# A transformer layer on eight cores: 64 of the weight chunks summed in the latents' stage, the output stage's sums moved behind its root on five buffers, and two reorderings in the feed-forward stage

**Profiler page.** The page is one execution under the profiler, slowest core; times in us unless marked ns, Lnnn a source line. Parts: engine busy times, 40 slices in busy tenths (PEclk is TensorE's granted clock), DMA queues, the critical chain, the costliest instruction groups (busy, mean ns, idle before and its releaser), DMA issues.

```text
span 3275.2 us, 47450 instructions; the slowest of 8 cores (3222.6 to 3275.2 us)
## 1 busy us (share of the span) xinstructions
PE 2801.9 (86%) x15810; PEld 1346.8 (41%) x15810; DVE 1748.1 (53%) x2840; ACT 1547.6 (47%) x2082; POOL 310.6 (9%) x391
## 2 busy tenths in 40 slices
PE   4878988888876677659889887999999999999998
PEld 2444544444433333323333333444444444444444
DVE  4647777676553332346666665442266667763231
ACT  1226666665542433336666664443345555554332
POOL 0022221222110000000000000011100000000111
PEclk9989999999888888879999998999999999999999
DMA  9428999998998777767777777787675555566675
GB/s 219 120 42 168 186 177 171 161 175 163 178 170 158 215 221 204 225 202 231 237 234 225 228 235 153 221 243 210 175 194 160 162 164 164 158 167 183 194 213 146
DMA packets 440588, 610.13 MB, mean 186 GB/s; under 512 B 318208, under 2 KB 318208, under 8 KB 432928
## 3 DMA queue, kind: packets, MB, share of 16 engines
q1 hardware_dynamic: 411584, 500.83, 59.6%
q0 software_dynamic: 28768, 106.28, 14.0%
HBM read 513.44 MB, written 37.75 MB: 168 GB/s over the span
## 4 chain that ended last, share of the span: by engine, by line
PE 24%; ACT 11%; DVE 9%; issue 5%; DVEq 4%; DMA 3%; ACTq 0%; POOL 0%; SPq 0%; POOLq 0%
PE ps L1616 18%; ACT stg L1313 8%; PE ps L1583 6%; DMA stg<-w_p 3%; DVE wreg L1404 3%; DVEq L1520 2%; DVE V L1436 2%; DVEq L1511 2%; DVE ps L1441 1%; ACT ga L1347 1%; DVE ps L1445 1%; DVE U L1429 1%; ACT sg L1341 0%; ACT U L1323 0%; DVE wreg L1408 0%
## 5 line engine op out<-in xcount | busy, mean ns | idle before, releaser
L1313 ACT ACTIVATE stg<-stg,cst,tcol 128x1024 int32<-128x1024 f32 x528 | 633.9, 1235 | 386.4 <-DMA stg<-w_p 384.3
L1404 DVE TENSOR_SCALAR wreg<-stg 128x1024 f16<-128x1024 int32 x528 | 360.9, 692 | 707.4 <-ACT stg L1313 651.8
L1583 PE MATMUL ps<-BBh,wreg 128*128 128x512 f16 x2816 | 641.4, 380 | 26.9 <-ACT ps L1328 15.7
L1583 PE MATMUL ps<-tb,wreg 128*128 128x512 f16 x2112 | 501.4, 388 | 108.5 <-DVE ps L1445 96.2
L1583 PEld LDWEIGHTS ps<-BBh,wreg 128*128 128x128 f16 x2816 | 275.5, 98 | 363.0 <-issue 34.7
L1616 PE MATMUL ps<-wreg,h_lo 128*128 128x512 f16 x1792 | 388.1, 379 | 0.0
L1583 PEld LDWEIGHTS ps<-tb,wreg 128*128 128x128 f16 x2112 | 204.8, 99 | 390.1 <-issue 169.4
L726 ACT ACTIVATE gb<-gb 128x1024 f32<-128x1024 f32 x180 | 191.0, 1061 | 246.0 <-DMA gb<-w_p 245.7
L794 ACT ACTIVATE P<-ps,stat 128x1024 bf16<-128x1024 f32 x128 | 142.6, 1114 | 254.1 <-DVE stat L1007 254.1
L1616 PEld LDWEIGHTS ps<-wreg,h_lo 128*128 128x128 f16 x1792 | 175.4, 98 | 211.4
L701 PE MATMUL ps<-wo,ot 128*128 128x512 bf16 x1024 | 241.2, 396 | 0.0
(11 more groups left out here) (120 smaller groups left out, 3213.6 us busy)
## 6 DMA issues: line engine op xcount, KB each, us to landing
stg<-w_p SPq DMA_DIRECT2D x528, 512.0 KB, 6.1
gb<-w_p SPq DMA_DIRECT2D x180, 512.0 KB, 5.3
ga<-w_p POOLq DMA_DIRECT2D x84, 512.0 KB, 5.8
xs<-x SPq DMA_DIRECT2D x16, 1024.0 KB, 6.4
xo<-x SPq DMA_DIRECT2D x16, 1024.0 KB, 10.7
x_new<-xo SPq DMA_DIRECT2D x16, 1024.0 KB, 7.5
xsl<-x_new POOLq DMA_DIRECT2D x64, 256.0 KB, 15.3
y<-xsl POOLq DMA_DIRECT2D x64, 256.0 KB, 3.6
```

What stands on the lines that cost most here:

```text
L1313: e.activation(stgi[J % NSTG], stg[J % NSTG][:, :], AF.Relu, bias=cst[:, 2:3], scale=tcol[:, m:m + 1]).then_inc(s_rnd, 1)
L1404: e.tensor_scalar(dst, stgi[J % NSTG], 2.0, -1.0, op0=OP.min, op1=OP.add).then_inc(s_wq, 1)
L1583: ins = e.matmul(o, w[:, kc * 128:(kc + 1) * 128], x[:, :, kc * 128:(kc + 1) * 128], start=(fresh and kc == 0), stop=(kc == 7), skip_group ...
```

**Old kernel.**

| | us |
|---|---|
| median of the runs shown (3264.97 and 3355.24) | 3310.1 |
| the profiled execution's own time | 3277.09 |
| its span on the slowest core (core 3) | 3275.2 |
| spans of all 8 cores | 3222.6 to 3275.2 |

**Task.**

```python
x = x + attn(layernorm(x))      # 16 heads, causal; q and kv through 512-wide latents,
                                # each with an rmsnorm, and a rotated part of 64 columns
def quantize(w):
    gamma = mean(abs(w))        # over the whole matrix
    return clip(round(w / (gamma + 1e-8)), -1, 1)
h = sigmoid(xn @ quantize(w1).T) * (xn @ quantize(w2).T)    # xn = layernorm(x)
x = x + h @ quantize(w3).T      # w1, w2: 5632 x 2048, w3: 2048 x 5632
```

**Modification.**

1. **Latents.** ACT's loop issues, at the start of t = 1 to 16, four chunk loads on its own DMA queue (into `gb0`, `gb1` and the two buffers `gl`, which lie where `epr1` and `opr1` are used later), and sums these four at the end of the same t: 64 chunks.
2. **Attention.** One chunk in every odd step instead of six steps in eight: 60 instead of 90. SP issues the load four steps ahead instead of two.
3. **Output.** Four chunks per tile instead of six (60 instead of 90), summed behind the root instead of before it, through five buffers: three in the place of the `PT` buffers, and `gb0` and `gb1`. GpSimd loads them instead of SP.
4. **FFN.** With 184 chunks done early, 80 instead of 84 are left for the first pass. ACT rounds the fourth half of a unit ahead of `v5copy` instead of behind it; DVE forms S1 and S3 (`bsum13`) behind `c22` and `u3` instead of before them; GpSimd waits for the eighth `rnd` before the spill (and so before its first chunk load too).

```diff
+LAT_TILES = range(1, 17)
+LAT_PER_TILE = 4
+N_LAT = LAT_PER_TILE * len(LAT_TILES)
+ATT_STEPS = [s for s in range(120) if s % 2]
+OUT_PER_TILE = 4
+N_EARLY = N_LAT + N_ATT + N_OUT
+N_OB = 5
...
@@ scalar: new helpers, and the latents' loop
+            def lat_load(k):
+                if k >= 4:
+                    e.wait_ge(s_gla, k - 3)
+                e.dma_start(gl[k % 4][:, :], chunk_src(k)
+                            ).then_inc(s_gl[k % 4], 16)
+            def lat_absum(k):
+                e.wait_ge(s_gl[k % 4], 16 * (k // 4 + 1))
+                e.activation(gl[k % 4][:, :], gl[k % 4][:, :], AF.Abs,
+                             accum_out=gpart[:, k:k + 1]).then_inc(s_gla, 1)
...
             for t in range(NT + 2):
+                if t in LAT_TILES:
+                    for k in range(LAT_PER_TILE):
+                        lat_load(LAT_PER_TILE * (t - 1) + k)
                 if t + 1 < NT:
                     lnsqrt(t + 1)
...
                 if t < NT:
                     xevac(t)
-                for c in LAT_ABS.get(t, []):
-                    absum(c)
+                if t in LAT_TILES:
+                    for k in range(LAT_PER_TILE):
+                        lat_absum(LAT_PER_TILE * (t - 1) + k)
@@ scalar: output stage
-                for c in chunks[:3]:
-                    absum(c)
                 if n >= 1:
                     ln_evac(n - 1)
-                for c in chunks[3:]:
-                    absum(c)
                 e.wait_ge(s_ob, n + 1)
...
                              bias=cst[:, 0:1]).then_inc(s_os, 1)
+                if n < 15:
+                    for k in range(OUT_PER_TILE):
+                        out_absum(OUT_PER_TILE * n + k)
@@ gpsimd, behind the last load of w_o
+            for k in range(N_OUT):
+                if k >= N_OB:
+                    e.wait_ge(s_goa, k - N_OB + 1)
+                elif k < 3:
+                    e.wait_ge(s_pv, NS)
+                else:
+                    e.wait_ge(s_ga, N_ATT)
+                e.dma_start(ob[k % N_OB][:, :], chunk_src(C_OUT + k)
+                            ).then_inc(s_go[k % N_OB], 16)
@@ FFN, gpsimd
         def _(e):
+            e.wait_ge(s_rnd, 8)
             for i in range(2):
                 e.dma_start(xt1_hbm.ap()[i, :, :],
@@ FFN, scalar
-                    rnd(J)
-                    rnd(J + 1)
-                    rnd(J + 2)
+                    for k in range(4):
+                        rnd(J + k)
                     v5copy(p, u)
-                    rnd(J + 3)
@@ FFN, vector
-                    if nxt:
-                        bsum13(u + 1)
                     c22(p, u)
                     u3(u)
                     if nxt:
+                        bsum13(u + 1)
                         e.drain()
                         bsum2(u + 1)
```

More of the change, by code:

```diff
@@ L30 @@
 CHUNKS = [(m, r, h) for m in range(3) for r in range(HC) for h in range(2)]
-ABS_OUT = 6
-_CACHE = {}
-def _chunk_schedule():
-    c = 0
-    lat, att, out = {}, {}, {}
-    for s in range(NS):
-        if s < 120 and s % 8 not in (0, 4):
-            att[s] = [c]
-            c += 1
-    for n in range(15):
-        out[n] = list(range(c, c + ABS_OUT))
-        c += ABS_OUT
-    return lat, att, out, c
-LAT_ABS, ATT_ABS, OUT_ABS, N_EARLY = _chunk_schedule()
+LAT_TILES = range(1, 17)
+LAT_PER_TILE = 4
+N_LAT = LAT_PER_TILE * len(LAT_TILES)
+ATT_STEPS = [s for s in range(120) if s % 2]
+N_ATT = len(ATT_STEPS)
+OUT_PER_TILE = 4
+N_OUT = OUT_PER_TILE * 15
+C_ATT = N_LAT
+C_OUT = N_LAT + N_ATT
+N_EARLY = N_LAT + N_ATT + N_OUT
+N_OB = 5
+_CACHE = {}
 def _ffn_chunks():
@@ L189, in build @@
     P = [P0, P1, P2]
-    PT = [sb(f"PT{i}", PW, BF16)[0] for i in range(3)]
+    PT0, pt_at = sb("PT0", PW, BF16)
+    PT = [PT0] + [sb(f"PT{i}", PW, BF16)[0] for i in range(1, 3)]
     assert place[0] <= nc.sbuf_usable_end, place[0]
@@ L214, in build @@
     ot = [sb(f"ot{i}", 2048, BF16, at=wh_at + 4096 * i)[0] for i in range(3)]
+    gl = [sb(f"gl{i}", 1024, F32, at=eo_at[2 + i])[0] for i in range(2)]
+    gl = [gb[0], gb[1], gl[0], gl[1]]
+    ob = [sb(f"ob{i}", 1024, F32, at=pt_at + 4096 * i)[0] for i in range(3)]
+    ob = ob + [gb[0], gb[1]]
     lo = [sb("lo0", 2048, F16, at=p2_at)[0], sb("lo1", 2048, F16, at=p_at)[0]]
@@ L251, in build @@
     s_ga = sem("ga")
+    s_gl = [sem(f"gl{i}") for i in range(4)]
+    s_gla = sem("gla")
+    s_go = [sem(f"go{i}") for i in range(N_OB)]
+    s_goa = sem("goa")
     s_sa, s_sd2 = sem("slot_act"), sem("slot_dve")
@@ L309, in _ @@
             ltrans(NT - 1)
-            for c in ATT_ABS.get(0, []) + ATT_ABS.get(1, []):
-                gload(c)
+            gload(0)
+            gload(1)
             def xoload(n):
@@ L328, in _ @@
                     P[s % 3][:, :]).then_inc(s_pt[s % 3], 16)
-                for c in ATT_ABS.get(s + 2, []):
-                    gload(c)
+                if s + 4 in ATT_STEPS:
+                    gload(ATT_STEPS.index(s + 4))
                 if s == 122:
@@ L804, in _ @@
                     evac(_a_slot(h, i), 6)
-                for c in ATT_ABS.get(s, []):
-                    absum(c)
+                if s in ATT_STEPS:
+                    att_absum(ATT_STEPS.index(s))
             def ln_evac(n):
@@ L815, in _ @@
             for n in range(NT):
-                chunks = OUT_ABS.get(n, [])
                 if 1 <= n and n + 1 < NT:
```

30 lines of the change are left out of this document (16 added, 14 removed).

**Estimate beforehand.** Limits differed by stage: load round trips in output, nearly full DMA in attention, PE in steady latents, PE waiting for DVE's `u3` in the FFN. From 3277.1 us, 75 - 35 - 105 - 12 - 76 - 36 = -189 gave 3088, range 3025 to 3190.

**After the run.** Change in run time: -6.5%.

| | us |
|---|---|
| after, median | 3060.8 |
| before, measured beside it | 3276.8 |
| ratio, with its 95% interval | 0.9354 [0.9327, 0.938] |
| forecast | 3088 (3025 to 3190) |

The change makes the kernel 6.5% faster. The profiled execution of after took 3058.6 us with a span of 3057.0, against 3277.1 and 3275.2 before.

A forecast was written before the change was run, and what follows sets the result against it.

The forecast's parts named there:

- Output, -105: Output stage: with the root freed from sums and five buffers, tiles fall from 24.6 to 16.5 us, bound by PE; 105 us less.
- Latents, +75: Latents' stage: ACT waits for four loads before issuing the next, so tiles take 14 us instead of 9.3; 75 us more.
- First pass, -76: FFN's first pass: both moves shorten the `u3` loop below PE's 12.1 us, so units take 12.2 us; 76 us less.
- second, -36: FFN's second pass: the same two moves bring units from 13.03 to 12.2 us; 36 us less.
- Start of the FFN, -12: Start of the FFN: with the spill delayed, the first weights land sooner; 12 us less, bounds -20 and +10.
- this wait goes: Start of the FFN: PE's 12.3 us wait for the first sums vanishes with the spill behind the eighth `rnd`.
- Attention, -35: Attention: 30 chunks fewer, with eleven later heads losing two chunks each at 1.75 us; 35 us less, bounds 10 and 66.
- rival 1: Whole kernel: memory rate is the ceiling everywhere, output tiles stay at 19.5 us; 3270 us, no change; 8%.
- Rival 2: FFN: something else holds the loop, such as `v5copy` behind four roundings; first pass -20, second 0; 3180 us; 12%.
- rival 3: Latents: PE's waits lower its clock, costing 4 us more on each of 11 tiles; 3132 us; 12%.
- Rival 5: Latents: loads land after 20.4 us twice in a turn, tiles take 33 us; slower, 3359 us; 3%.
- Rival 4: Latents near pure transfer cost, with attention at -55; 3029 us; 14%.

The follow-up runs named there:

- e3: Changed kernel with the output stage's four sums ahead of the root again, still on five buffers; 3071.0 us in its profiled execution, output 230.4 us between transposes of `lo`.
- e4: Changed kernel with two buffers in the output stage instead of five, sums behind the root; 3094.0 us in its profiled execution, output 262.8 us.
- e5: Changed kernel with the output stage's four sums ahead of the root and on two buffers; 3103.9 us in its profiled execution, output 270.7 us.
- E1: Changed kernel without the latents' 64 chunk loads and sums; 3018.3 us, ratio 0.9219 to before, latents 251.4 us.
- e2: Changed kernel with each latents' load issued right behind a sum, three ahead, instead of four together at the turn's start; 3073.3 us, ratio 0.9435, latents 320.9 us.
- e6: Kernel before with only the FFN's fourth rounding moved ahead of `v5copy`; ratio 0.9679, first pass 519.6 us, second 521.2 us.
- E9: Changed kernel with GpSimd's first three FFN chunk loads ahead of its wait for the eighth rounding and the spill; ratio 0.9353, second `V` after 36.5 us.
- E10: Changed kernel with all attention loads, but ACT's sums there reading 8 of 1024 columns; 3047.6 us, ratio 0.9343, attention 751.5 us.

**Why the prediction was right, and where it wasn't.**

The total, 3088 forecast and 3061 measured, lies inside the range; its 27 us of error are the sum of larger ones of both signs.

- **Output, -105: right for the tiles, and short for the stage.** The tile takes 15.6 us (16.5 forecast), PE is what is late next, DMA just hides four chunks at 262 GB/s, and the tiles gained 105.7 us. Another 15.7 came ahead of them, in the first tile, to which the forecast gave no term: there the root no longer waits for sums whose chunks have not landed. The step "the root waits for no sum any more" explains this part. For the tiles behind it holds only with two buffers: e3 shows that with five the order is worth nothing there, e4 and e5 that the buffers are worth 29 to 43 over the stage. The forecast did not take these two apart.
- **Latents, +75: the mechanism was right, the size was not.** E1 confirms that chunks are the whole cost. The step that was mis-sized is the 14 us for a tile, built from "only then issues the next four" with 3.3 us a turn in which no chunk moves. Over t = 3 to 15 the period was 154.0 / 12 = 12.8 us against 11.0 before, the turns with projections included, so 1.8 us more a turn instead of some 4.4 (4.7, and 3 where PE projects). Half of the sums did not wait at all: the four loads run while ACT, DVE and PE work on the tile. Closing the pause in which no chunk moves did not pay either: in e2 x and the transposes land late. The start was under-priced instead: 24 us in place of 14.
- **First pass, -76 and second, -36: right.** They measured -80.4 (42 units, the long one among them) and -40.4. The loop from `u3` to `u3` had been the bound, PE's 12.1 us came next, and the added DMA load (share 0.86) did not hold it back. The two moves were priced as a sum of 1.9 and 1.2 us; e6 shows that the first alone had reached PE's floor, so the second one added at most 6 and 1 us. Its own price is not borne out: alone it shortened a unit of the second pass by 0.57 us (13.03 to 12.46), not by 1.2. With the first move in place that cost nothing.
- **Start of the FFN, -12: right up to the first `V` (20.6 us; 24 forecast), wrong from there.** The step that failed is "this wait goes", with its possible return in units 1 and 2 put down as a bound only. The chunk loads stood behind the new wait too, ACT's sums wait for them, and the roundings behind these sums. E9 shows it.
- **Attention, -35: too much by the medians, and near the one profile by luck.** The profiles of before and after differ by 31.9 us, the medians over all runs by 15, and the same code by up to 22 between runs. The step that was too large is "eleven later ones lose two chunks each" at the full transfer of 1.75 us, read from a head of core 3. There before's heads 5 to 15 took 46.2 to 51.8 us. Over the cores the median head took 43.9 to 48.5 us up to the twelfth, and only the thirteenth to fifteenth 48.7 to 52.3; in e6 these three alone were above 46. In after thirteen of the fifteen heads whose length can be read on core 3 took 43.9 to 47.2 us, about as forecast, and the last two 53.6 and 48.1. E10 shows that ACT's part of a chunk is not the price.
- **The rivals.** The ceiling of the memory rate (rival 1) is refuted by 262 GB/s in output and 249 in the first pass, where 241 was the most seen before. Rival 2 is refuted by the units of 12.1. The low clock in latents (rival 3) came in part, 0.84 where before had 0.92, but its price is inside the 22 us. Rival 5 asked for waits of 20 us twice in each turn; one turn alone had waits of that size, 28.2 us in all. Rival 4 was nearest by its sum, but attention did not reach -55 and latents lie between its +36 and the forecast.

**What to carry to other kernels.**

Guests in an engine's order cost little as long as their data has landed: give their loads enough buffers for a whole period. Then look at the turns in which nothing can have landed yet, the first of a stage above all: there their place in the order decides what waits. Before measuring a stage, choose markers that leave none of it in its neighbour: taken from its first `lo` on, the output stage here shows 15.7 us less of gain than it had, and with five buffers nothing of what the order is worth. Before a wait is put at the head of a queue, write down every transfer behind it and who sums, rounds or evacuates behind those. When two edits shorten the same loop, compute the engine's floor first, since the second edit may have nothing left to gain.

**What the runs showed of the hardware.**

- A core held 262 GB/s over 200 us in output, and with five chunks a tile 284 (core 3) and 293 GB/s (core 6), with all eight cores loading; before, 241 was the highest window. The ceiling was not met at the rates forecast for it.
- A higher DMA share need not be a higher rate: in latents 0.78 (after, core 3) and 0.94 (e2, core 6) carried 221 and 223 GB/s, and on core 3 0.93 carried 207. What rose there were the landing times (x 7.8 to 14.2 us, transposes 6.9 to 11.6). The share of the DMA engines taken by itself would have called e2 the better use.
- The load of w3's sum spread over the partitions (64 KB) took 19.0 us on core 3 of before and 11.2 on core 3 of after. No effect of the change can be read from that: over the eight cores it is 8.4 to 19.0 us in before and 6.9 to 21.3 in after. One landing of a small load on one core says little.
